# The row of inverse degrees is spread by TensorE and ScalarE instead of by a round trip through DRAM

## The edit

The DRAM tensor and the two transfers per graph are gone. TensorE now transposes the two columns of inverse degrees, each broadcast to 128 columns, into ps0 (`dT`, after the product `y` and before `x1T`), and ScalarE copies the 256 numbers per partition to `w_bc` (`wbc`, after `x1` and before `x1T_hi`). The next graph's first product into ps0 (`v`) waits for that copy, and the multiplication `u` waits for the copy instead of the transfer.

```diff
--- before.py
+++ after.py
@@ -188,10 +188,9 @@
 
         ld_xT, ld_x, ld_A0, ld_A1, ld_A3, stored = [
             [sem(f"{name}_{q}") for q in range(2)] for name in ("ld_xT", "ld_x", "ld_A0", "ld_A1", "ld_A3", "stored")]
-        row_out, ld_row = [[sem(f"{name}_{q}") for q in range(2)] for name in ("row_out", "ld_row")]
         names = """xT_hi xT_lo xb v_ps ccol v_hi v_lo t_ps t_hi t_lo sT_ps eT pT pT_hi pT_lo pv_ps inv0 z0
             st0 mv0 ve0 rs0 nb0 x1
-            HT bsafe brec b_hi b_h b_lo HTw HTb_hi HTb G_ps G_hi G_lo dsafe drec dinv
+            HT bsafe brec b_hi b_h b_lo HTw HTb_hi HTb G_ps G_hi G_lo dsafe drec dinv dT_ps wbc
             x1T_ps x1T_hi x1T_lo y2_ps sjc siT_ps zs lk y2_hi y2_lo e1 T T_hi T_lo y10_ps y1 y0
             z1_ps den1 inv1 w1 w1_hi w1_lo z2_ps h1 z1n st1 mv1 ve1 rs1 nb1 x2
             x2_hi x2_lo x2b uT_ps u u_hi u_lo h_ps r sq r_hi r_lo sqa sqb sqs y_ps ss_ps
@@ -235,8 +234,6 @@
         gam_col, bet_col = cols[:, 10:14], cols[:, 14:18]
         ab_col = cols[:, 18:19]
         aw_sum = cols[:, 20:22]
-
-        deg_rows = nc.dram_tensor("deg_rows", (B, N), F32, kind="Internal").ap()
 
         block = ctx.enter_context(nc.Block())
 
@@ -300,16 +297,6 @@
                 sp.wait_ge(s["outp"], m + 1)
                 sp.dma_start(tiles(A["out"][m]), O3[m % 2][:, :, :]).then_inc(stored[m % 2], 16)
 
-            def degree_row(m):
-                sp.wait_ge(s["dinv"], m + 1)
-                with nc.allow_non_contiguous_dma(reason="one number per node"):
-                    sp.dma_start(deg_rows[m].rearrange("(t p) -> p t", p=P), deg_inv(m % G)).then_inc(row_out[m % 2], 16)
-
-            def degree_spread(m):
-                freed(sp, s["u"], m + 1 - G)
-                sp.wait_ge(row_out[m % 2], 16 * (m // 2 + 1))
-                sp.dma_start(w_bc[m % G][:, :], deg_rows[m].partition_broadcast(P)).then_inc(ld_row[m % 2], 16)
-
             def turn(k, op, lag):
                 if 0 <= k - lag < B:
                     op(k - lag)
@@ -325,8 +312,6 @@
                 reload(k, load_x, 1)
                 turn(k, store, 7)
                 reload(k, load_A3, 4)
-                turn(k, degree_row, 3)
-                turn(k, degree_spread, 3)
             for q in range(2):
                 sp.wait_ge(stored[q], 16 * (B // 2))
 
@@ -516,6 +501,10 @@
                 freed(act, s["u2_ps"], at(G))
                 high_part(GB[g][:, 0], ps[0][:, :, 0:N], "G_hi")
 
+            def wbc(g, at, loaded):
+                act.wait_ge(s["dT_ps"], at())
+                act.activation(w_bc[g][:, :], bank(0, 0)[:, 0], ACT.Copy).then_inc(s["wbc"], 1)
+
             def x1T_hi(g, at, loaded):
                 act.wait_ge(s["x1T_ps"], at())
                 high_part(RA1[:, 0], bank(1, 0), "x1T_hi")
@@ -620,6 +609,7 @@
                 run(x1, 1)
                 if k == 1:
                     layer3_high()
+                run(wbc, 1)
                 run(x1T_hi, 1)
                 run(ya_sb, 4)
                 run(yb_hi, 4)
@@ -899,7 +889,7 @@
 
             def u(g, at, loaded):
                 dve.wait_ge(s["uT_ps"], at())
-                dve.wait_ge(ld_row[g % 2], loaded())
+                dve.wait_ge(s["wbc"], at())
                 dve.tensor_tensor(U2[:, :, :], bank(2, 0), w_bc[g][:, None, :].to_broadcast([P, DT, N]), ALU.mult)\
                     .then_inc(s["u"], 1)
 
@@ -1079,8 +1069,7 @@
                 vw = (v_hi, v_lo)
                 lhs, rhs = lambda j, k, a: RA0[:, a, k, tl(j)], lambda j, k, b: vw[b][:, k, :]
                 pe.wait_ge(s["xT_hi"], at())
-                freed(pe, s["G_lo"], at(1))
-                freed(pe, s["dinv"], at(1))
+                freed(pe, s["wbc"], at(1))
                 high_terms(outs, lhs, rhs, DT, "lhs", per_bank=1)
                 pe.wait_ge(s["xT_lo"], at())
                 low_terms(outs, lhs, rhs, DT, "lhs", per_bank=1).then_inc(s["v_ps"], 1)
@@ -1123,6 +1112,13 @@
                         last = pe.matmul(ps[0][:, i, 0:DY], HT[:, k, tl(i)], HTb[:, 1, k, :], start=False,
                                          stop=(k == NT - 1))
                 last.then_inc(s["G_ps"], 1)
+
+            def dT(g, at, loaded):
+                pe.wait_ge(s["G_lo"], at())
+                pe.wait_ge(s["dinv"], at())
+                for j in range(NT):
+                    last = pe.transpose(bank(0, 0)[:, 0, tl(j)], deg_inv(g)[:, j:j + 1].to_broadcast([P, P]), ident[:, :])
+                last.then_inc(s["dT_ps"], 1)
 
             def transpose(layer, X):
                 for d in range(DT):
@@ -1281,6 +1277,7 @@
                 run(z2, 1)
                 run(gram, 0)
                 run(y, 2)
+                run(dT, 0)
                 run(x1T, 0)
                 run(ss, 2)
```

## The program it belongs to

```python
H = (adj != 0); w = adj[first row]
Dn = 1 / einsum('nce,ne->nc', H, w)      # one number per node
Be = 1 / H.sum(axis=1)
def conv(x, W, b):
    m = Be[:, :, None] * einsum('nce,nch->neh', H, x @ W.T)
    return Dn[:, :, None] * einsum('nce,neh->nch', H, m) + b
h = relu(conv(x, W1, b1)); y = conv(layer_norm(h), W2, b2)
x = layernorm(x + y + x)                 # y + x is the layer's own output
```

## The kernel as it stood

| | before |
|---|---|
| time, median of 3 | 984.96 us (984.83 to 987.52) |
| the profiled execution | 987.52 us, span 985.7 us |
| busy: PE, PEld | 932.9 us (95%), 888.6 us (90%) |
| busy: DVE, ACT, POOL | 788.2 us (80%), 688.0 us (70%), 676.6 us (69%) |
| granted TensorE clock | 0.98 |
| DMA queue of the loads and stores | 58.65 MB, 22.1% of 16 engines |
| DMA deg_rows<-sm | x32, 1.0 KB, 7.8 us to landing |
| DMA w_bc<-deg_rows | x32, 128.0 KB, 4.4 us to landing |

### Profiler output for the unedited kernel

One profiled execution on the slowest core, in us unless ns is written; L12 is line 12 of the kernel. 1 busy time (PEld: TensorE's weight loads), 2 busy tenths in 40 slices (PEclk: granted clock), 3 DMA queues, 4 the chain that ended last, 5 costly groups with the idle time before them and its releaser, 6 DMA issues.

```text
span 985.7 us, 20377 instructions
## 1 busy us (share of the span) xinstructions
PE 932.9 (95%) x6904; PEld 888.6 (90%) x6904; DVE 788.2 (80%) x2967; ACT 688.0 (70%) x1415; POOL 676.6 (69%) x713
## 2 busy tenths in 40 slices
PE   6678999999999999999999999999999999999973
PEld 5568999999999999999999999999999999999862
DVE  3656788888888888888888888888888888888753
ACT  2256678777777777777777777777777777777631
POOL 1245787777777877777778777777787777777641
PEclk9799999999999999999999999999999999999995
DMA  8111121222232112222222212223212123111100
GB/s 250 34 49 60 60 49 48 51 71 70 66 70 69 51 46 53 71 71 65 71 69 51 61 38 71 67 69 71 71 49 66 33 71 90 36 49 38 29 11 22
DMA packets 72408, 59.95 MB, mean 61 GB/s; under 512 B 15600, under 2 KB 71920, under 8 KB 72304
## 3 DMA queue, kind: packets, MB, share of 16 engines
q1 hardware_dynamic: 72304, 58.65, 22.1%
HBM read 50.21 MB, written 8.42 MB: 59 GB/s over the span
## 4 chain that ended last, share of the span: by engine, by line
PE 91%; DVE 4%; ACT 2%; POOL 1%; issue 1%; DMA 0%; SPq 0%; ACTq 0%; POOLq 0%; DVEq 0%
PE ps L1032 45%; PE ps L1039 23%; PE ps L1021 14%; PE ps L1130 3%; PE ps L1123 1%; PE ps L1118 1%; PE ps L1045 1%; PE ps L1217 1%; POOL RL L345 1%; PE ps L1157 1%; DMA cols<-in_bkey 0%; ACT X L452 0%; DVE sm L748 0%; DVE wk_lo L714 0%; DVE Y L763 0%
## 5 line engine op out<-in xcount | busy, mean ns | idle before, releaser
L349 POOL TENSOR_TENSOR sm<-sm,minus_half 128x2 f32<-128x2 f32 x128 | 100.5, 785 | 113.6 <-DVE sm L759 112.1
L1032 PE MATMUL ps<-Y,RB 128*128 128x258 f32 x768 | 111.3, 288 | 7.9 <-DVE Y L763 4.6
L452 ACT ACTIVATE X<-Z,sm 128x256 f32<-128x256 f32 x192 | 104.7, 597 | 17.0 <-DVE Z L965 10.5
L1032 PEld LDWEIGHTS ps<-Y,RB 128*128 128x128 f32 x768 | 98.8, 191 | 9.1 <-DVE Y L763 5.2
L748 DVE BATCH_NORM_STATS2 sm<-Z 128x6 f32<-128x256 f32 x256 | 95.8, 416 | 2.3
L345 POOL TENSOR_TENSOR RB<-E,RB 128x512 fp32r<-128x512 f32 x64 | 83.0, 1297 | 6.4 <-ACT RB L447 6.1
L1021 PE MATMUL ps<-wk_hi,RA 128*128 128x512 f32 x256 | 85.6, 396 | 0.2 <-DVE Y L763 0.2
L345 POOL TENSOR_TENSOR RL<-R,RH 128x1024 fp32r<-128x1024 f32 x32 | 76.7, 2396 | 3.0 <-ACT RH L447 3.0
L447 ACT ACTIVATE Y<-ps 128x512 fp32r<-128x512 f32 x96 | 57.5, 599 | 26.2 <-DVE K L858 24.5
L1032 PE MATMUL ps<-RA,RB 128*128 128x256 f32 x512 | 71.6, 282 | 4.3 <-ACT RB L480 3.1
L345 POOL TENSOR_TENSOR RB<-U,RB 128x512 fp32r<-128x512 f32 x32 | 41.6, 1299 | 48.9 <-ACT RB L447 48.9
(11 more groups left out here) (193 smaller groups left out, 3233.7 us busy)
## 6 DMA issues: line engine op xcount, KB each, us to landing
A<-in_adjT SPq DMA_DIRECT2D x96, 256.0 KB, 3.3
xT<-in_xT SPq DMA_DIRECT2D x32, 256.0 KB, 2.7
x<-in_x SPq DMA_DIRECT2D x32, 256.0 KB, 3.0
out_x<-O SPq DMA_DIRECT2D x32, 256.0 KB, 2.2
w_bc<-deg_rows SPq DMA_DIRECT2D x32, 128.0 KB, 4.4
st_w<-in_W2T SPq DMA_DIRECT2D x1, 512.0 KB, 5.9
st_w<-in_W1T SPq DMA_DIRECT2D x1, 512.0 KB, 5.9
deg_rows<-sm SPq DMA_DIRECT2D x32, 1.0 KB, 7.8
```

The costliest lines, as they stand in the source:

```text
L349: pool.tensor_tensor(rstd(l, g), veps(l, g), minus_half[:, :], ALU.pow).then_inc(s["rs" + l], 1)
L452: last = act.activation(dst[:, t, :], src[:, t, :], ACT.Identity, bias=nbias(l, g)[:, t:t + 1], scale=rstd(l, g)[:, t:t + 1])
L1032: pe.matmul(out, lhs(i, k, a), rhs(i, k, b), start=(i % per_bank == 0 and k == 0 and m == 0), stop=False)
```

## On the chip

The edit cost 1.1% of the run time.

The changed kernel takes 995.66 us (median of 4, 993.33 to 999.15), the kernel before, run beside it, 984.89 us (984.51 to 987.52): a ratio of 1.0107, 95% interval 1.0079 to 1.0135. The profiled executions are 995.82 us (span 994.0 us) after and 987.52 us (span 985.7 us) before, 8.3 us apart.

A forecast was written before the change was run, and what follows sets the result against it. The prediction took TensorE to bound the kernel, at 91% of the chain that ended last. It added 7.0 us for the transposes and zero gain from the transfers to 984.96 us: 992.0 us, range 988.5 to 996.5 us.

The forecast's parts named there:

- the transfers give nothing back: DMA queues: removing the degree row's round trip through DRAM gains zero, as it was ready long before its reader.
- The rival that a freed SyncE queue: Filling and draining: without 64 small transfers, loads come earlier, giving about 981 us; faster by over 0.3% had chance 0.05.
- the copy fits: ScalarE, each graph: the new copy ends 0.1 to 0.2 us before it would delay others; missing by 0.1 us adds 3 us.
- two transposes cost 0.22 us a graph, times 32 = 7.0 us: TensorE queue: the new pair costs what the existing pair does, 0.22 us in each of 32 graphs, 7.0 us.
- it pushes everything behind it on by 0.22 us: TensorE queue, every graph: the pair need not wait for the low part of G and delays later work by 0.22 us.

The follow-up runs named there:

- the later comparison: The changed kernel run once more as it is, against the kernel before: 993.80 us, ratio 1.0076 (1.0051 to 1.0102).

## Review

### Why the prediction was right in its cause and short in its sum

**Main cause.** The change puts two transposes per graph on TensorE, which has no idle time from 150 to 900 us: it is busy 750 of 750 us there, before and after, and its table of waits is empty. With those two instructions alone added to the kernel before, the first to the last multiplication by the inverse degrees took 871.24 us, against 864.78 us before and 871.16 us in the changed kernel. With the transposes left out of the changed kernel, so that ScalarE copied columns of the graph's product G = H Be H^T in place of the degrees and no transfers were made, the whole kernel was at 0.9997 of before (0.9982 to 1.0012) and at 28.110 us a graph, against 28.109 before and 28.324 in the changed kernel.

The busy times of 300 us in the dense part, before and after, show how full it is. Columns: the stretch, its length, then busy time and instructions of PE, PEld, DVE, ACT and POOL, granted clock, DMA share, GB/s.

```profile
400.00:700.00 300.00, 300.00 (x2290) 288.90 (x2289) 256.32 (x968) 226.65 (x470) 223.97 (x234) 1.00 0.23 61
```

```profile
400.00:700.00 300.00, 300.00 (x2297) 289.15 (x2296) 253.84 (x958) 228.76 (x476) 221.79 (x231) 1.00 0.19 58
```

Matmuls overlap, so 300 of 300 us need not mean the limit; the weight loads, at 288.90 us, tell more. The Trainium skill has this in "Perfetto Trace Analysis", section "Identifying the Most-Contended Engine": for TensorE the busy share of matmuls is not a good measure of how close it is to its peak, and that of weight loads is one to judge by. By that rule 288.90 / 300 = 96% is in use, and the trace agrees, as 0.21 us of new work came out as 0.214 us a graph.

**Right: the transfers give nothing back.** The prediction counted the removed round trip (7.8 and 4.4 us to landing) as zero, since no instruction waited for it. With the copy put in place of the transfers and no transposes, the period was 28.110 us, as before, and the DMA share fell from 0.23 to 0.19 in the changed kernel with no gain. No run takes the transfers out by themselves, so a small gain that the copy ate up is not excluded. The rival that a freed SyncE queue would shorten the filling and draining of the pipeline and bring 981 us did not come: VectorE began the low part of the first graph's G at 42.42 us before and 42.45 us after, and the end behind the last multiplication grew from 46.42 to 47.12 us.

**Right, with luck in the terms: the copy fits.** It was to end 0.1 to 0.2 us ahead of the next user of its PSUM tile, and it ended 0.20 us ahead. The prediction had it start 0.36 us after the pair's first weight load and last 0.54 us; it started 492.20 - 491.69 = 0.51 us after and lasted 0.38 us. The two errors cancel. In the first graph it does not fit that way: with the copy alone the next product waited for it and started 1.19 us after the low part of G began, 0.4 us later than before; in the changed kernel the transposes queued ahead of that product cover the copy.

**Right in kind, slightly too high: two transposes cost 0.22 us a graph, times 32 = 7.0 us.** Measured: 6.38 us from the first multiplication to the last, 31 periods of 0.206 us on average, 0.214 us in the dense part.

**Failed: "it pushes everything behind it on by 0.22 us", applied to the first graph too.** There the step of the pipeline does not look like one in the middle. VectorE is held up by the preparation of weights (in the kernel before it splits them into high and low parts from 37.74 to 42.0 us) and writes the low part of G so late that TensorE sat idle 4.0 us for it in the kernel before. Before, only the next product stood behind that wait, and started 0.78 us after the write began. Now the pair and the four transposes of X1, the output of the first layer, stand between, at a granted clock of 0.50 (43.19 to 44.44 us), and the product starts 1.99 us after: 1.2 us later, where the sum had 0.22. With the transposes alone added to the kernel before it was 1.93 us, so the pair and its place in the queue make nearly all of it. Putting the four transposes back ahead of the pair in the first graph won nothing (1.99 us again), as the product then waited for the copy. To the first multiplication the changed kernel lost 1.19 us in one profiled execution and 1.08 us in the other, the transposes alone 0.85 us; these differ also by when the clock rose again, which no run separates. The sum was read from one step in the middle.

**Failed: no term for the end.** The stretch behind the last multiplication is 0.70 us longer (46.42 to 47.12 us). It is 46.57 us with the transposes alone, 46.76 us with the copy alone and 47.27 us in the second profiled execution of the changed kernel. The last period, ahead of it, also varies: 23.36 us before, 22.14 us with the copy alone. The granted clock differs there: from 930 to 940 us 0.83 before and 1.00 with the copy alone; from 940 to 950 us 1.00 and 1.00, and 0.83 in the changed kernel, where it is 0.83 from 950 to 960 us too. I take the clock as the cause of these differences, but no run isolates it, and the cause of the 0.70 us stays open.

**The rest is spread between executions.** 984.96 + 6.4 + 1.2 + 0.7 = 993.3 us is what the traces add up to. The median was 995.66 us, 2.4 us above it. Executions of both kernels mostly come near certain levels: the changed one near 993.3, 995.5 and 998.5 us, the one before near 985 and 988 us. In the first comparison the median of before fell on its low level and that of after did not, hence 10.8 us between the medians; in the later comparison it was 993.80 - 987.50 = 6.3 us, with the opposite luck. Two profiled executions whose first G comes at the same time (42.42 and 42.45 us) differ by 8.3 us. That is the best figure for the change, of which 6.4 + 1.2 = 7.6 us are traced to the pair and its place, and 0.7 us are not. The predicted 992.0 us was 1.3 us short of the traces' sum and 3.7 us short of the median, inside the range of 988.5 to 996.5 us. Where the median fell among the levels is chance that the prediction did not treat.

### What to carry to other kernels

Here one engine's queue was full, a slow transfer that nobody waited for cost nothing that could be measured, and the fast replacement on the full engine cost its spacing in the queue, once per item. Look for who waits for a transfer before replacing it by compute. Price an added instruction from the distance between the starts of its like in the queue (0.105 us here), not from its duration (0.27 us), and read the first and the last items apart from the dense part: an instruction that waits for a late result holds back everything queued behind it, as the pair did in the first graph (1.2 us against 0.21 us).

### What the runs showed of the hardware that was not expected

The start of the kernel has more than one speed, whatever the kernel. TensorE's timeline of two executions of the changed kernel, 995.82 us first and 993.44 us second, at the first product:

```profile
11.20 1.71 PE L1035 MATMUL ps<-cols,R 128*128 128x1 f32 x8
...
14.20 0.42 PE L1022 MATMUL ps<-v_hi,RA 128*128 128x258 f32 x1
14.41 0.42 PE L1022 MATMUL ps<-v_lo,RA 128*128 128x258 f32 x1
```

```profile
11.56 0.95 PE L1035 MATMUL ps<-cols,R 128*128 128x1 f32 x8
...
13.27 0.28 PE L1022 MATMUL ps<-v_lo,RA 128*128 128x258 f32 x1
13.39 0.28 PE L1022 MATMUL ps<-v_hi,RA 128*128 128x258 f32 x1
```

The same matmuls start 0.21 us apart in the one and 0.12 us apart in the other, though the granted clock reads 1.00 for both stretches. Matmuls of this form also start 0.21 us apart later in the same trace, from 44.80 us on, where the granted clock reads 0.50. Two stretches of the slower execution (columns as above, the granted clock third from the end):

```profile
14.00:16.00 2.00, 2.00 (x11) 2.00 (x11) 0.68 (x16) 0.00 (x0) 0.00 (x0) 1.00 0.98 247
44.00:46.00 2.00, 2.00 (x11) 1.92 (x10) 0.60 (x1) 0.90 (x2) 0.00 (x0) 0.50 0.00 0
```

So I take the early slow stretch as one at the lower of the clock's two levels, 1.2 GHz, that the record does not show. The faster execution has TensorE at the quick pace from about 11.5 us on. Its first G was 2.3 us earlier (40.17 against 42.45 us), and its time 2.4 us shorter. With the copy alone the profiled execution stayed at the slow pace longer still: four matmuls of one form took 1.05 us from 24.29 us on, against 0.64 us in the kernel before, with the granted clock at 1.00 in both. Its first G came at 44.83 us and it took 989.62 us, though the same kernel's median was 986.14 us. Its mean granted clock reads 0.984; the executions of the changed kernel above 997 us read 0.982 or 0.983, and those below 996 us 0.977 to 0.979. That suggests a long slow start for the level near 998.5 us too, but none of those was profiled. A difference of 2 us between two kernels that fill a pipeline this way can be of that origin, and comparing from a mark inside the trace takes it out.
